# Attention probabilities: scores of four heads at once in four PSUM banks, q and k projected into the misc banks, chunk 0 prepared in the tail

## Chip, core and metric

One NeuronCore of a Trainium2 chip. The metric is the device time of one execution in microseconds; lower is better. TensorE (PE) multiplies into PSUM, VectorE (DVE) and ScalarE (ACT) read PSUM, GpSimd (POOL) works between SBUF tiles, SyncE (SP) issues transfers. Each engine works through its own queue in order; semaphores are the only ties between them.

## What is computed

A transformer block on `x` of 16 sequences x 256 tokens x 128 channels: a layer norm, and on its result both an attention with 16 heads of 8 channels, a relative-position bias and a causal mask, and a mixture of 8 SwiGLU experts with 4 kept per token. Their sum is added to `x`.

```
xn = layernorm(x)
q, k, v = xn @ Wq.T + bq, xn @ Wk.T + bk, xn @ Wv.T + bv      # 16 heads of 8
sim  = q @ k.T + rel_emb[bucket(i - j)] * scale, masked where j > i
attn = softmax(sim) @ v @ Wo.T + bo
w    = softmax over the 4 largest of (xn @ router.T + rb), 0 elsewhere
gate, up = split(xn @ gate_up[e].T + bias); gate = min(gate, 7); up = clip(up, -7, 7)
ffn  = sum_e w[e] * ((up + 1) * gate * sigmoid(1.702 * gate) @ down[e].T + down_bias[e])
out  = x + attn + ffn
```

## The kernel before

Tokens go through in 8 tiles of 512 (two sequences of 256). The mixture is cut into 16 chunks of 128 hidden channels. The order on every engine is written out by hand in a function `body(t, last)` for each engine, and a tile has three stages.

First stage: chunks `AHEAD` to 15 (`AHEAD` is 6, so ten chunks). For each, `gate_up` multiplies gate and up (three matmuls each, with weights and activations split in a high and a low part) into the banks GATE and UP, ACT applies Silu and the biases, DVE clips and multiplies (`clip_up`, `activate`), GpSimd multiplies with the combine weights (`weigh`), and `down` on PE accumulates into the bank Y, nine chunks behind (`LAG`). Beside the chunks run 16 pairs of score maxima (`PAIRS_BESIDE` says how many pairs each chunk has): ACT writes the bias of two heads into a wide pair of banks, PE adds four products of q and k, DVE takes row maxima. The maxima are then transposed and sent by a transfer into a row of q, so that a later product already has them subtracted.

Probabilities: 32 units, four to a group, eight groups; a unit is one head of one sequence, 384 columns of scores. `prob_scores` computes a unit's scores with two matmuls from 32 rows of q and k into one of two banks, S[0] and S[1], in turn. `add_bias` on DVE adds the head's bias and writes `probs`; `exponents` on ACT takes two units at once; `weigh_values` on PE multiplies a group's four units with v into the bank PV, in two halves (`kt`), which stand one behind each half group of scores. Between them PE has five downs, the router, the projections of q (into GATE) and k (into UP) for the next tile, the transposes of combine weights and of heads, and both halves of chunk 0 of the next tile.

Tail: the projection of v, the last downs, `weigh_values` of the last group, transposes and normalising of the heads, chunks 1 to 5 of the next tile, the output projection and the residual.

A class `Bank` holds a PSUM bank with a `full` and a `free` semaphore; `fill` waits until the last contents were read, `read` waits for the fill, `skip` counts a use that another engine waits for. Two banks make each wide tensor: "scores" is S[0] and S[1], "values_misc" is PV and M0. GATE, UP, Y and M1 have banks of their own. SP's queue holds, per tile: the maxima, the combine weights out to memory and back spread over all partitions, six transfers of q and k into rows once the last scores of the tile have been computed, the output.

## Time and profile before

| | |
|---|---|
| median of 3 runs | 633.09 us (627.76 to 636.06) |
| the profiled execution | 630.02 us |
| its span, first to last instruction | 628.0 us |
| PE busy | 586.4 us (93% of the span) |
| DVE busy | 489.8 us (78%) |
| ACT busy | 461.1 us (73%) |
| POOL busy | 224.1 us (36%) |

Busy time of PE counts a matmul from its start to its modelled end, so 93% doesn't mean that PE could do no more. In a timeline row the numbers are the start in the span, the time, the engine, the line of the kernel, the operation with output and inputs, and how many instructions were merged. A row can be preceded by idle time; the engine and line that ended it stand in brackets. The start of the next row tells how long the engine was taken; a row's own time includes the way through the array and may overlap with the next.

### The profile page before, as it was taken

The page shows a single profiled execution, that of the slowest core. Times are in us where ns is not written, and L with a number is a line of the kernel's source. Part 1 is how long each engine was busy: PE and PEld are TensorE (multiplying, and loading weights), DVE is VectorE, ACT ScalarE, POOL GpSimd, SP SyncE. Part 2 cuts the span into 40 slices and gives each one's busy share as a digit, 9 for nine tenths or more (in the row PEclk, how much of TensorE's full clock was granted, in tenths as well). Part 3 has the DMA queues.
Part 4 walks back from the last instruction along what each step waited for, and adds up shares of the span by engine and source line. Part 5 has one row for each costly group of instructions (what it writes and reads, how often), then busy time and mean ns, then how long its engine had stood idle before and what let it go on. Part 6 is the DMA issues. An engine that isn't in the chain of part 4 may idle for free.

```text
span 628.0 us, 10138 instructions
## 1 busy us (share of the span) xinstructions
PE 586.4 (93%) x3596; PEld 349.5 (56%) x3596; DVE 489.8 (78%) x1050; ACT 461.1 (73%) x724; POOL 224.1 (36%) x189
## 2 busy tenths in 40 slices
PE   4889999999999999999999999999999999999996
PEld 3545556555565556655566555656456555665452
DVE  4898886987779867897769978698767987589871
ACT  3767577887777877877777967788777786797661
POOL 5764323533144421443215422343314441044200
PEclk9999999999999999999999999999999999999998
DMA  6850006100250005200061000610034000610000
GB/s 206 273 199 1 3 10 227 51 2 2 95 182 11 4 1 201 86 1 3 1 236 51 3 2 26 218 44 3 2 114 156 1 3 2 217 53 1 3 2 17
DMA packets 27378, 42.56 MB, mean 68 GB/s; under 512 B 2504, under 2 KB 17920, under 8 KB 25152
## 3 DMA queue, kind: packets, MB, share of 16 engines
q1 hardware_dynamic: 27040, 41.77, 19.5%
q8 instruction: 28, 0.46, 0.3%
q14 instruction: 22, 0.18, 0.1%
q10 hardware_dynamic: 288, 0.16, 0.1%
HBM read 26.82 MB, written 2.25 MB: 46 GB/s over the span
## 4 chain that ended last, share of the span: by engine, by line
PE 70%; DVE 17%; issue 7%; ACT 4%; DMA 1%; SPq 0%; POOL 0%; ACTq 0%; DVEq 0%; POOLq 0%
PE y L427 15%; PE scores L459 8%; PE values_misc L471 8%; PE gate L369 5%; DVE row_max L907 4%; PE up L369 4%; PE gate L371 4%; PE gate L370 4%; PE up L371 3%; PE up L370 3%; DVE s_buf L902 3%; DVE u_buf L897 3%; DVE row_max L908 3%; PE values_misc L483 3%; DVE probs L916 2%
## 5 line engine op out<-in xcount | busy, mean ns | idle before, releaser
L1092 POOL TENSOR_TENSOR aw_buf<-s_buf,comb_all 128x512 f32<-128x512 f32 x128 | 167.4, 1308 | 263.4 <-DVE s_buf L902 171.3
L916 DVE TENSOR_TENSOR probs<-scores,bias 128x384 f32<-128x384 f32 x256 | 133.7, 550 | 37.3 <-PE scores L460 34.8
L695 ACT ACTIVATE probs<-probs 128x768 f32<-128x768 f32 x128 | 106.8, 847 | 56.6 <-DVE probs L916 56.5
L427 PE MATMUL y<-aw_buf,dn_t 128*128 128x512 f32 x256 | 141.6, 640 | 0.0
L902 DVE SCALAR_TENSOR_TENSOR s_buf<-s_buf,u_buf 128x512 f32<-128x512 f32 x128 | 105.9, 828 | 4.3
L671 ACT ACTIVATE s_buf<-gate,gate_bias 128x512 f32<-128x512 f32 x128 | 87.8, 686 | 21.8 <-PE gate L371 18.2
L677 ACT ACTIVATE u_buf<-up,up_bias 128x512 f32<-128x512 f32 x128 | 87.7, 685 | 0.6
L897 DVE TENSOR_SCALAR u_buf<-u_buf 128x512 f32<-128x512 f32 x128 | 72.4, 566 | 14.0 <-ACT u_buf L677 14.0
L369 PE MATMUL gate<-xn_hi,gu_lo 128*128 128x512 f32 x128 | 79.1, 618 | 3.8 <-ACT s_buf L671 3.0
L459 PE MATMUL scores<-q_rows,k_rows 32*128 32x256 f32 x256 | 65.9, 381 | 8.1 <-DVE probs L916 6.3
L459 PEld LDWEIGHTS scores<-q_rows,k_rows 32*128 32x128 f32 x256 | 33.8, 182 | 66.6 <-DVE probs L916 34.0
L640 ACT COPY values_misc<-bias 128x768 f32<-128x768 f32 x64 | 51.4, 804 | 24.5 <-DVE row_max L908 21.7
L471 PE MATMUL values_misc<-probs,v_one 128*32 128x256 f32 (+1 forms) x1024 | 66.2, 343 | 0.0
L640 ACT COPY scores<-bias 128x768 f32<-128x768 f32 x64 | 51.5, 804 | 8.3 <-DVE row_max L908 3.7
L907 DVE TENSOR_REDUCE row_max<-values_misc 128x2 f32<-128x512 f32 x64 | 44.1, 688 | 15.0 <-PE values_misc L443 15.0
L369 PE MATMUL up<-xn_hi,gu_lo 128*128 128x512 f32 x128 | 53.8, 421 | 0.7 <-ACT u_buf L677 0.7
L907 DVE TENSOR_REDUCE row_max<-scores 128x2 f32<-128x512 f32 x64 | 43.7, 683 | 9.8 <-PE scores L443 9.8
L427 PEld LDWEIGHTS y<-aw_buf,dn_t 128*128 128x128 f32 x256 | 39.7, 191 | 20.4 <-issue 15.3
L371 PE MATMUL gate<-xn_hi,gu_hi 128*128 128x512 f32 x128 | 50.9, 398 | 0.0
L370 PE MATMUL gate<-xn_lo,gu_hi 128*128 128x512 f32 x128 | 50.8, 397 | 0.0
L371 PE MATMUL up<-xn_hi,gu_hi 128*128 128x512 f32 x128 | 50.4, 394 | 0.0
L370 PE MATMUL up<-xn_lo,gu_hi 128*128 128x512 f32 x128 | 50.1, 391 | 0.0
(113 smaller groups left out, 818.3 us busy)
## 6 DMA issues: line engine op xcount, KB each, us to landing
comb_all<-comb_dram SPq DMA_DIRECT2D x16, 1024.0 KB, 5.8
q_rows<-qk_hi SPq DMA_DIRECT2D x16, 256.0 KB, 4.2
k_rows<-qk_hi SPq DMA_DIRECT2D x16, 256.0 KB, 4.2
x_in<-in_x SPq DMA_DIRECT2D x8, 256.0 KB, 3.2
probs<-in_gu_t SPq DMA_DIRECT2D x8, 256.0 KB, 5.3
bias<-dist_dram SPq DMA_DIRECT2D x4, 512.0 KB, 6.1
q_rows<-qk_lo SPq DMA_DIRECT2D x8, 256.0 KB, 4.2
k_rows<-qk_lo SPq DMA_DIRECT2D x8, 256.0 KB, 4.3
```

The lines of the kernel that those rows point to most:

```text
L369: nc.tensor.matmul(dst, lo, rhs_hi, start=True, stop=False)
L370: nc.tensor.matmul(dst, hi, rhs_lo, start=False, stop=False)
L371: return nc.tensor.matmul(dst, hi, rhs_hi, start=False, stop=True)
L427: nc.tensor.matmul(Y.ps[:], dn_t[:, k, :], aw_buf[:, k % AW_SLOTS, :], start=False, stop=False).then_inc(slot_free, 1)
L459: nc.tensor.matmul(s.ps[:, 0:SEQ], k[:, P:SEQ], q, start=True, stop=True)
L471: mm = nc.tensor.matmul(PV.ps[32 * r:32 * r + 32, kt * P:256], v_one[:, 2 * (1 - b) + 1 - kt, h * (HD + 1):h * (HD + 1) + 32], p[:, 256 * ...
L640: nc.scalar.copy(wide[w][:, :, 0:384], bias[:, h:h + 5:4, :]).then_inc(seeded[w], 1)
L695: nc.scalar.activation(p, p, ACT.Exp).then_inc(probs_ready, 1)
L902: nc.vector.scalar_tensor_tensor(s, s, CLIP, u, ALU.min, ALU.mult).then_inc(act_ready, 1)
L907: nc.vector.tensor_reduce(row_max[:, 2 * b + 1, h:h + 5:4], wide[w][:, :, 0:SEQ], AX.X, ALU.max)
L916: nc.vector.tensor_tensor(probs[:, u % P_SLOTS, :], s.ps[:, 0:384], bias[:, h, :], ALU.add).then_inc(s.free, 1)
L1092: nc.gpsimd.tensor_tensor(aw_buf[:, k % AW_SLOTS, :], s_buf[:, k % SU_SLOTS, :], comb_all[:, k // 2, :], ALU.mult).then_inc(weighted, 1)
```

## The change

S[0] becomes both banks of "scores" and S[1] both banks of GATE and UP. `prob_scores` takes two units at a time into the two banks of one of them: four matmuls, two row groups, one signal; a group's four units are issued one behind the other. `add_bias` takes both units in one instruction of 768 columns. `weigh_values` takes both halves at once. q is projected into M1 and k into M0, one group apart, each copied and split by itself. Chunk 0 moves from the probabilities to the start of the tail, `AHEAD` falls to 5, so that chunk 5 joins the first stage with one pair of maxima taken from chunk 14. Two downs move from the tail into the probabilities, and the projection of v moves ahead of the seventh weighing. DVE's router arithmetic, row statistics and normalising keep their order and stand behind other adds.

The constants, the banks and PE's program:

```diff
-AHEAD = 6
+AHEAD = 5
-PAIRS_BESIDE = (1, 1, 1, 2, 2, 2, 2, 2, 2, 1)
+PAIRS_BESIDE = (1, 1, 1, 1, 2, 2, 2, 2, 2, 1, 1)
...
-        GATE = Bank("gate")
-        UP = Bank("up")
+        gate_up_ps = ctx.enter_context(nc.psum_tensor("gate_up", [P, 2, 512], F32))
+        GATE = Bank("gate", ps=gate_up_ps[:, 0, :])
+        UP = Bank("up", ps=gate_up_ps[:, 1, :])
-        S = [Bank("scores0", ps=wide[0][:, 0, :]), Bank("scores1", start=1, ps=wide[0][:, 1, :])]
+        S = [Bank("scores0", ps=wide[0]), Bank("scores1", ps=gate_up_ps)]
...
             def prob_scores(u, b, r, g):
-                s = S[u % 2]
+                s = S[u // 2 % 2]
                 pr.fill(s)
-                rows = slice(32 * r, 32 * r + 32)
-                q, k = q_rows[rows, g, b * SEQ:(b + 1) * SEQ], k_rows[rows, g, (1 - b) * SEQ:(2 - b) * SEQ]
-                nc.tensor.matmul(s.ps[:, 0:SEQ], k[:, P:SEQ], q, start=True, stop=True)
-                nc.tensor.matmul(s.ps[:, SEQ:SEQ + P], k[:, 0:P], q[:, P:SEQ], start=False, stop=True,
-                                 skip_group_check=True).then_inc(s.full, 1)
+                for k0, q0, c0, c1 in ((P, 0, 0, SEQ), (0, P, SEQ, SEQ + P)):
+                    for i in range(2):
+                        rows = slice(32 * (r + i), 32 * (r + i) + 32)
+                        q, k = q_rows[rows, g, b * SEQ + q0:(b + 1) * SEQ], k_rows[rows, g, (1 - b) * SEQ + k0:(1 - b) * SEQ + k0 + P]
+                        mm = nc.tensor.matmul(s.ps[:, i, c0:c1], k, q, start=(k0 == P), stop=True, skip_group_check=(k0 == 0))
+                mm.then_inc(s.full, 1)
...
+                for b in (GATE, UP):
+                    pe.wait_ge(b.free, pr.released(b))
                 for grp in range(8):
                     if grp % 4 == 0:
                         pe.wait_ge(max_loaded[grp // 4], max_n[grp // 4].step())
-                    first, second = units(4 * grp, 4 * grp + 2), units(4 * grp + 2, 4 * grp + 4)
-                    for u in first:
+                    for u in units(4 * grp, 4 * grp + 4):
                         prob_scores(*u)
-                    if grp >= 2:
-                        weigh_values(grp - 2, 1)
-                    if grp in (0, 1, 3, 4):
-                        down(next(late))
-                    if not last:
-                        if grp == 2:
-                            project_q()
-                        if grp == 5:
-                            transpose_combine()
-                        if grp == 7:
-                            gate_up_half(0, 1)
-                    for u in second:
-                        prob_scores(*u)
-                    if grp >= 1:
-                        weigh_values(grp - 1, 0)
                     if grp == 0:
                         down(next(late))
+                    if grp == 2 and not last:
+                        project_q(M1)
+                    if grp == 3 and not last:
+                        project_k(M0)
+                    if grp < 6 or last and grp == 6:
+                        down(next(late))
+                    if grp == 1 and not last:
+                        router()
+                    if grp == 7 and not last:
+                        project_v()
+                    if grp:
+                        weigh_values(grp - 1)
                     if grp == 5:
+                        if not last:
+                            transpose_combine()
                         transpose_heads(0)
                     if grp == 6:
                         transpose_heads(1)
-                    if not last:
-                        if grp == 1:
-                            router()
-                        if grp == 2:
-                            project_k()
-                        if grp == 4:
-                            gate_up_half(0, 0)
-                weigh_values(6, 1)
-                if not last:
-                    project_v()
-                down(next(late))
-                weigh_values(7, 0)
-                weigh_values(7, 1)
-                down(next(late))
+                if not last:
+                    pe.wait_ge(S[1].free, pr.released(S[1]))
+                    gate_up(0)
+                weigh_values(7)
+                for k in late:
+                    down(k)
+                if not last:
+                    gate_up_half(1, 0)
                 transpose_heads(2)
                 if not last:
-                    gate_up(1)
+                    gate_up_half(1, 1)
                 transpose_attn(0)
                 transpose_heads(3)
```

On ACT:

```diff
                     if grp == 2 and not last:
-                        copy_qk()
+                        copy_qk(0, M1)
                     if grp == 3 and not last:
                         router_exp()
+                    if grp == 4 and not last:
+                        copy_qk(1, M0)
...
                 if not last:
                     load_table(ACT.Silu)
+                    gate_half(0)
                 copy_heads(7)
                 if not last:
+                    up_half(0)
+                    gate_up(1)
                     pr.skip(M1)
-                    gate_up(0)
                 copy_attn(0)
```

On DVE:

```diff
-                nc.vector.tensor_tensor(probs[:, u % P_SLOTS, :], s.ps[:, 0:384], bias[:, h, :], ALU.add).then_inc(s.free, 1)
+                nc.vector.tensor_tensor(probs[:, u % P_SLOTS:u % P_SLOTS + 2, :], s.ps[:, :, 0:384], bias[:, h:h + 5:4, :],
+                                        ALU.add).then_inc(s.free, 1)
...
-                        if u == 27:
+                        if u == 26:
                             normalise()
-                    if u == 25:
+                    if u == 24:
                         norm_heads(0)
-                    if u == 29:
+                    if u == 28:
                         norm_heads(1)
```

The rest of the diff follows from these: counts in the queues of SP, DVE and GpSimd, and `weigh_values` without its `kt`.

## Rows read from the trace of the kernel before

**Rows 1.** The page, part 4: the chain that ended last, by engine.

```profile
PE 70%; DVE 17%; issue 7%; ACT 4%; DMA 1%; SPq 0%; POOL 0%; ACTq 0%; DVEq 0%; POOLq 0%
```

**Rows 2.** Windows, tile 3's probabilities: us; busy PE, PEld, DVE, ACT, POOL; clock.

```profile
290.64:317.54 26.90, 25.44 (x204) 13.85 (x203) 21.59 (x60) 19.66 (x33) 7.66 (x7) 1.00 0.02 8
```

**Rows 3.** Groups by line and shape: busy, mean ns; idle before, its releaser.

```profile
L916 DVE TENSOR_TENSOR probs<-scores,bias 128x384 f32<-128x384 f32 x256 | 133.7, 550 | 37.3 <-PE scores L460 34.8 <-issue 0.2
...
L459 PE MATMUL scores<-q_rows,k_rows 32*128 32x256 f32 x256 | 65.9, 381 | 8.1 <-DVE probs L916 6.3
...
L907 DVE TENSOR_REDUCE row_max<-values_misc 128x2 f32<-128x512 f32 x64 | 44.1, 688 | 15.0 <-PE values_misc L443 15.0
```

**Rows 4.** Waits, summed: us in total, times, longest.

```profile
PE misc L409 <- DVE combine L883: 3.7, 7, 0.6
```

**Rows 5.** PE's timeline in tile 3's probabilities (start, us, engine, line, operation).

```profile
290.64 0.39 PE L459 MATMUL scores<-q_rows,k_rows 32*128 32x256 f32 x2
...
291.02 1.12 PE L427 MATMUL y<-aw_buf,dn_t 128*128 128x512 f32 x2
...
298.55 0.42 PE L471 MATMUL values_misc<-probs,v_one 128*32 128x128 f32 x8
298.91 0.50 PE L369 MATMUL gate<-xn_hi,wqk_lo 128*128 128x512 f32 x1
...
300.20 0.64 PE L471 MATMUL values_misc<-probs,v_one 128*32 128x256 f32 x8
300.77 0.50 PE L369 MATMUL up<-xn_hi,wqk_lo 128*128 128x512 f32 x1
...
316.05 0.50 PE L369 MATMUL up<-xn_hi,gu_lo 128*128 128x512 f32 x1
...
316.94 0.38 PE L459 MATMUL scores<-q_rows,k_rows 32*128 32x256 f32 x1
...
317.54 0.86 PE L471 MATMUL values_misc<-probs,v_one 128*32 128x256 f32 x16
318.33 1.16 PE L402 MATMUL misc<-wv,xn_rev 128*128 128x128 f32 x8
```

**Rows 6.** PE's timeline in tile 3's first stage: two pairs of score maxima.

```profile
281.55 0.39 PE L443 MATMUL values_misc<-k_rows,q_rows 31*128 31x256 f32 x2
281.57 0.38 PE L443 MATMUL scores<-k_rows,q_rows 31*128 31x256 f32 x2
...
281.94 1.12 PE L427 MATMUL y<-aw_buf,dn_t 128*128 128x512 f32 x2
```

**Rows 7.** DVE's timeline in tile 3's probabilities.

```profile
290.64 1.64 DVE L902 SCALAR_TENSOR_TENSOR s_buf<-s_buf,u_buf 128x512 f32<-128x512 f32 x1
...
313.66 0.25 DVE L921 RECIPROCAL recip<-values_misc 128x16 f32<-128x16 f32 x1
...
314.15 1.01 DVE L916 TENSOR_TENSOR probs<-scores,bias 128x384 f32<-128x384 f32 x2
315.07 1.11 DVE L830 TENSOR_SCALAR xn<-x_in,mean_var,rstd 128x128 f32<-128x128 f32 x4
```

**Rows 8.** PE's timeline in tile 3's first stage: two consecutive chunks begin.

```profile
263.08 0.50 PE L369 MATMUL gate<-xn_hi,gu_lo 128*128 128x512 f32 x1
...
265.04 0.50 PE L369 MATMUL gate<-xn_hi,gu_lo 128*128 128x512 f32 x1
```

**Rows 9.** GpSimd's timeline in tile 3.

```profile
304.27 2.50 POOL L1083 TENSOR_TENSOR qk_lo<-qk,qk_hi 128x512 fp32r<-128x512 f32 x2 [9.40 <-ACT qk_hi L652]
...
312.56 1.01 POOL L1071 TENSOR_TENSOR rstd<-var_eps,minus_half 128x4 f32<-128x4 f32 x1 [5.23 <-DVE var_eps L825]
```

**Rows 10.** SP's queue in tile 3.

```profile
317.68 1.24 SPq L309 DMA_DIRECT2D q_rows<-qk_hi  x2
```

**Rows 11.** Windows of 1 us in the last tile; clock after the engines.

```profile
611.00:612.00 1.00, 0.99 (x4) 0.93 (x4) 0.97 (x4) 0.58 (x2) 0.00 (x0) 0.56 0.00 0
...
617.00:618.00 1.00, 1.00 (x6) 0.50 (x3) 0.00 (x0) 0.37 (x1) 0.00 (x0) 0.53 0.00 0
```

More of the change, by code:

```diff
@@ L200, in units @@
         def units(first, last):
-            return [(u, u // 16, u % 4, u % 16 // 4) for u in range(first, last)]
+            return [(u, u // 16, u % 4, u % 16 // 4) for u in range(first, last, 2)]
         def first_chunk(t):
@@ L290, in store_combine @@
             def store_combine():
-                pr.wait(M1.free, pr.skip(M1))
+                pr.wait(M1.free, pr.skip(M1, 2))
                 if weighted_n.now() > 0:
@@ L338, in body @@
                     for b in range(2):
-                        pr.wait(S[b].full, pr.skip(S[b], 16))
+                        pr.wait(S[b].full, pr.skip(S[b], 8))
                     load_rows()
@@ L343, in body @@
                 pr.skip(M1, 2)
-                pr.wait(M0.free, pr.skip(M0, 7 if not last else 5))
+                pr.wait(M0.free, pr.skip(M0, 8 if not last else 5))
                 sp.dma_start(out_view[t], x_res[:]).then_inc(stored, 16)
@@ L429, in open_banks @@
             def open_banks(*banks):
-                for b in banks:
-                    mm = nc.tensor.matmul(b.ps[:, 0:384], gu_hi[:, 0:P], xn_hi[:, 0:384], start=True, stop=True)
+                for ps in banks:
+                    mm = nc.tensor.matmul(ps[:, 0:384], gu_hi[:, 0:P], xn_hi[:, 0:384], start=True, stop=True)
                 mm.then_inc(opened, 1)
@@ new lines, in prob_scores, with weigh_values @@
+                mm.then_inc(s.full, 1)
+            def weigh_values(grp):
+                b, g = divmod(grp, 4)
+                pr.fill(PV)
+                pe.wait_ge(probs_ready, probs_n.step(2))
+                for kt in range(2):
+                    for r in range(4):
+                        h, p = 4 * r + g, probs[:, (4 * grp + r) % P_SLOTS, :]
+                        mm = nc.tensor.matmul(PV.ps[32 * r:32 * r + 32, kt * P:256],
+                                              v_one[:, 2 * (1 - b) + 1 - kt, h * (HD + 1):h * (HD + 1) + 32],
+                                              p[:, 256 * kt:256 + 128 * kt],
+                                              start=(kt == 0), stop=(kt == 1), tile_position=(0, 32 * r))
+                mm.then_inc(PV.full, 1)
+                freed["heads", grp] = pr.released(PV)
@@ L508, in _ @@
             pr.fill(S[0])
[L509 to L511 removed]
+            nc.tensor.matmul(S[0].ps[0:HEADS, 0, 0:SPAN], rel[:], onehot, start=True, stop=True).then_inc(S[0].full, 1)
+            for i, (semaphore, n) in enumerate(((Y.free, 1), (slot_free, AW_SLOTS), (PV.free, 1))):
                 nc.tensor.matmul(PV.ps[0:HEADS, 4 * i:4 * i + 4], rel[:], onehot[:, 0:4], start=True, stop=True).then_inc(semaphore, n)
@@ L689, in exponents @@
             def exponents(u):
-                for s in S:
-                    pr.skip(s)
-                    act.wait_ge(s.free, pr.released(s))
+                s = S[u // 2 % 2]
+                pr.skip(s)
+                act.wait_ge(s.free, pr.released(s))
                 p = probs[:, u % P_SLOTS:u % P_SLOTS + 2, :]
@@ L787, in body @@
                     gate_up(4)
-                    gate_up(5)
             for t in range(N):
```

118 lines of the change are left out of this document (42 added, 76 removed).

## Prediction

> **What bounds the kernel now.** The chain of work that ended last comes first: PE holds 70% of it and DVE 17% [rows 1], so time is gained where PE waits or works badly, not where ACT or GpSimd idle. The reader then cuts one middle tile (tile 3; the tiles repeat) into three stages on PE's timeline: chunks 6 to 15 with the score maxima, the probabilities, and a tail with chunks 1 to 5 and the output. In the probabilities, from 290.64 to 317.54, PE shows as busy for 25.44 of 26.90 us and DVE for 21.59, at full clock [rows 2]. That busy share misleads: a score block's rows start when its first unit may start, and the block stretches while the second bank is still being drained. So the groups with the releasers come next. DVE's add of the bias (550 ns for 384 columns, 256 times) is preceded by 37.3 us of idle, 34.8 of it until PE's scores; PE's scores are preceded by 8.1 us of idle, most of it until that same add [rows 3]. Each of the two engines waits for the other, two banks apart. PE also stands 0.53 us per tile (3.7 over 7) for the combine weights [rows 4].
>
> **The change part by part**, per tile, on PE's path.
>
> Score blocks. A block of two units costs 0.38 us when both banks are free (290.64 to 291.02). The sixteen blocks of tile 3, each from its first matmul to the next work on PE, add up to 8.10 us (the first 290.64 to 291.02, the last 316.94 to 317.54; 16 blocks) [rows 5]. The new block holds four units in four row groups, in the order that the score maxima already use. There, eight matmuls of two pairs run side by side: they start at 281.55 and 281.57 and the next work follows at 281.94, 0.39 us [rows 6]. Eight such blocks are 3.12 us, so 4.98 us go, if what a late bank costs is counted apart as waiting. With them goes the old idle, 1.01 us (8.1 over 8 tiles) plus the 0.53 for the combine weights, which are asked for later behind an extra down: 1.54 us.
>
> Waiting that comes instead. A wide add has 768 columns. By the slope between 384 columns (550 ns) and the 512 of a reduction (688 ns) [rows 3] it lasts 0.96 us; two adds in a row end 1.01 us after the first starts, so one follows another after 0.46 us, and a wide one after 0.46 + 0.41 = 0.88 (an estimate from these rows). DVE thus saves just 0.04 us a pair. At the start DVE is held until 292.28 by the last activation of chunk 15, which takes 1.64 us [rows 7], so the two wide adds of group 0 end 2.6 and 3.5 us after 290.64. PE is back after one block and two downs of at most 1.12 each [rows 5], 2.6, and gets its second pair out 0.9 to 1.0 late; I take 1.0. At the end `gate_up(0)` must wait for the last add, since the gate and up banks are now score banks. From the first scores of group 6 DVE has four wide adds (3.52), two `norm_heads` (313.66 to 314.15: 0.49 each) and `normalise` (1.11) [rows 7], 5.6 us from 0.4 on, so it ends at 6.0. PE meanwhile has two blocks (0.78), two weighings (1.58), `project_v` (at most 1.16 [rows 5]) and four transposes (taken as half of that to all of it), 4.1 to 4.7. It waits 1.3 to 1.9; I take 1.6, `gate_up(0)`, `weigh_values(7)` and everything in the tail queued behind it. In the middle groups, where router arithmetic and row statistics stand between two adds, I take 0.9, between nothing and the 1.9 of the end. Together 3.5; bounds 1.5 (as much as now) and 5.5.
>
> Weighing in one go. Halves cost 0.36 (298.55 to 298.91) and 0.57 (300.20 to 300.77), both together 0.79 (317.54 to 318.33) [rows 5]. Seven groups were split: 7 x 0.14 = 0.98 us go.
>
> Chunk 0 and chunk 5. The two halves of chunk 0 leave the probabilities: 2 x 0.89 (316.05 to 316.94) [rows 5] = 1.78 us. In the tail chunk 0 takes the place of chunk 5, nothing. Chunk 5 with one pair of maxima joins the first stage, where a chunk with one pair takes 1.96 us (263.08 to 265.04) [rows 8]; the pair it brings is taken from chunk 14, worth 0.2 to 0.39 us as two took 0.39 [rows 6]. That stage grows by 1.66 (1.6 to 1.96). In the tail ACT now loads its table before the first gate half and DVE copies v before the first activation; PE's own work covers most, and I add 0.4 (0 to 1.0).
>
> Moved at no price: two downs go from tail to probabilities and `project_v` one place forward, all still in PE's queue. q and k through the two misc banks issue the same matmuls and copies; the copies of k come one group later on ACT and on GpSimd's queue, with `xn_rev` and `rstd` behind them, which GpSimd's long idle hides (304.27 to 306.8 for both differences, then nothing until 312.56 [rows 9]). If that cover goes, rival three begins. SP's six loads of q and k rows wait for the last score block; it issues the first at 317.68 [rows 10], with the whole tail still to come before a chunk reads them, so a move of 2 us either way hides. The counts in its queue change, not its order.
>
> **Sum.** Probabilities and tail: -4.98 - 1.54 - 0.98 - 1.78 + 3.5 + 0.4 = -5.4 us. First stage +1.66. Net -3.7 per tile, for tiles 0 to 6 with the first stage of tiles 1 to 7: -26. The last tile has blocks, weighing and waits, but neither projections nor chunk 0; I take -4 (0 to -8). The profiled execution, 630.0 us with a span of 628.0, becomes 600. The median of the runs shown lies 0.5% above it, so 603 us is predicted.
>
> **A rule that speaks against it.** PE's block gets twice as dense while DVE's drain stays as long, and the row for the add shows DVE waiting for PE, not PE for DVE, in most of its idle [rows 3]. The Trainium skill, TensorEngine Tiling (Array Packing), Performance Considerations, says that tiling speeds up TensorE but not the evacuation of PSUM, which may become the bottleneck. By that rule the 4.98 us would mostly return as waiting, which is the first rival; by the row it should not, since the drain has slack today.
>
> **Rivals.** One, the drain sets the pace: every late bank costs PE as much as at the end, and waits reach 5.5 us. For: about 19 us of DVE work per tile remain (21.59 less the held activation and sixteen times 0.04), and group 6 has three more things than adds. Against: DVE idles 5 of 26.9 us now [rows 2]. Net -1.7 per tile and -2 at the end: 616 on the profiled run, 619.
>
> Two, the clock. In the last tile, where the probabilities have no projections and no chunk 0 between them, the granted clock was halved to 1.2 GHz from 611 to about 617.5 us [rows 11], after a stretch of narrow matmuls with short idle moments on PE. Such a stretch now ends the probabilities of every tile, from the down of group 5 to `gate_up(0)`, without the half chunk that stood in it. About 6.4 us at half speed lose 3.2 us of work; once in each of seven tiles that is 22 us: 625. Against: `project_v` and whole weighings stand in it, and the middle tiles' probabilities kept the full clock [rows 2]. The Trainium skill, TensorE: Matmul & The Clock Gate, A second HAM failure mode, tells of PE idling briefly while it cycles through PSUM banks until the clock drops; no middle tile shows that so far.
>
> Three, slower: `normalise` in front of the last two adds. It needs `rstd`, which GpSimd makes after the difference of k (1.25 us), `xn_rev` and 1.0 us of its own [rows 9], and that difference now comes one group later. With adds 28 and 30 queued behind `normalise` on DVE, and `gate_up(0)` behind add 30, each us of delay is a us per tile. It decides from 3.7 us of delay per tile on; at 6.5, ACT's copies of k falling behind two further groups, it gives 7 x 2.8 - 2 = +18, 651 us. Against: `rstd` waits 5 us for its input today, not for the queue.
>
> **How the numbers follow.** Forecast 0.60 (589 to 613 by its bounds), drain 0.15 (619), clock 0.17 (613 to 629, as few or all tiles fall), slower 0.05, the rest anything. The low end 589 is the forecast with no more waiting than today; the high end 627 takes in the drain and most of the clock. A measurement of this kernel tells about 2% from no change, that is 620 and 646: faster has the forecast, most of the drain and half of the clock, 0.78; same 0.16; slower 0.06.
>
> **What will show it.** Score blocks of four units near 0.39 us where both slots are free, and about 0.76 where split; wide adds at 0.96 us; weighing rows of sixteen at 0.79; PE idle before `gate_up(0)` with the add as releaser, 1.3 to 1.9 us; the clock at full in windows around it; `normalise` released by the add before it and not by GpSimd; the step from tile to tile 3.7 us shorter. The prediction is wrong if the wide add lasts well over 1 us, if the blocks don't run four abreast, if the tail waits for ACT's table, or if the clock falls in middle tiles.

## The result, and the profile after

| | before | after |
|---|---|---|
| median | 633.09 us (5 runs, 627.76 to 636.06) | 605.21 us (5 runs, 604.49 to 606.89) |
| the profiled execution | 630.02 us | 605.21 us |
| its span | 628.0 us | 603.3 us |

The ratio is 0.9575, 95% interval 0.9524 to 0.9626. The forecast was 603 us.

The page of the kernel after, part 4, the chain that ended last by engine. PE's 70% has become 49% and DVE's 17% has become 33% [rows 1]: the chain now changes over to DVE where PE waits for an add.

```profile
PE 49%; DVE 33%; issue 9%; ACT 8%; DMA 0%; POOL 0%; DVEq 0%; ACTq 0%; POOLq 0%
```

Part 5 of the same page, the add in its two slots (busy, mean ns; idle before). It answers to the 550 ns and the 37.3 us of [rows 3]: 768 columns take 950 and 946 ns, and DVE's idle in front of them is 31.6 us, nearly all of it until PE's scores.

```profile
L907 DVE TENSOR_TENSOR probs<-scores,bias 128x768 f32<-128x768 f32 x64 | 60.8, 950 | 31.6 <-PE scores L463 31.5
...
L907 DVE TENSOR_TENSOR probs<-gate_up,bias 128x768 f32<-128x768 f32 x64 | 60.6, 946 | 0.0
```

PE's timeline of the kernel after, tile 3's probabilities, and of its tail the only wait and the start of chunk 5 (start, us, engine, line, operation; idle before it and its releaser in brackets). It answers to [rows 5].

```profile
279.00 0.39 PE L463 MATMUL scores<-q_rows,k_rows 32*128 32x256 f32 x2
...
279.39 1.98 PE L428 MATMUL y<-aw_buf,dn_t 128*128 128x512 f32 x4
281.56 0.44 PE L463 MATMUL scores<-q_rows,k_rows 32*128 32x256 f32 x4 [0.19 <-DVE probs L907]
282.43 0.44 PE L463 MATMUL gate_up<-q_rows,k_rows 32*128 32x256 f32 x4 [0.42 <-DVE probs L907]
...
284.65 0.86 PE L474 MATMUL values_misc<-probs,v_one 128*32 128x256 f32 x16
285.43 0.39 PE L463 MATMUL scores<-q_rows,k_rows 32*128 32x256 f32 x2
...
285.82 0.50 PE L370 MATMUL misc<-xn_hi,wqk_lo 128*128 128x512 f32 x1
...
293.53 0.44 PE L463 MATMUL scores<-q_rows,k_rows 32*128 32x256 f32 x4
294.80 0.44 PE L463 MATMUL gate_up<-q_rows,k_rows 32*128 32x256 f32 x4 [0.83 <-DVE probs L907]
295.17 1.12 PE L428 MATMUL y<-aw_buf,dn_t 128*128 128x512 f32 x2
...
298.83 0.86 PE L474 MATMUL values_misc<-probs,v_one 128*32 128x256 f32 x16 [0.39 <-ACT heads_t L693]
300.04 0.66 PE L485 MATMUL values_misc<-ident,heads_t 128*128 128x128 f32 x4 [0.35 <-DVE attn L915]
300.62 0.44 PE L463 MATMUL scores<-q_rows,k_rows 32*128 32x256 f32 x4
...
301.27 1.16 PE L403 MATMUL misc<-wv,xn_rev 128*128 128x128 f32 x8
302.36 0.86 PE L474 MATMUL values_misc<-probs,v_one 128*32 128x256 f32 x16
304.15 0.50 PE L370 MATMUL gate_up<-xn_hi,gu_lo 128*128 128x512 f32 x1 [0.93 <-DVE probs L907]
...
309.99 0.65 PE L485 MATMUL values_misc<-ident,heads_t 128*128 128x128 f32 x4 [0.30 <-DVE attn L915]
...
316.38 0.47 PE L370 MATMUL gate_up<-xn_hi,gu_lo 128*128 128x512 f32 x1
```

Two kinds of block are to be seen. Where both slots are free, four units take 0.39 us (279.00 to 279.39, 285.43 to 285.82); five of the eight blocks are of this kind. Where one slot is late, the block stretches: 1.24 us in group 1 (281.56 to 282.80), 1.64 in group 5 (293.53 to 295.17), 0.65 in group 7 (300.62 to 301.27). Of the seven brackets four name the add on DVE, two DVE's head norm, and one ACT's copy of the heads.

DVE's timeline beside it, answering to [rows 7]: the last activation of chunk 15, the first adds, and `normalise`.

```profile
278.99 1.65 DVE L893 SCALAR_TENSOR_TENSOR s_buf<-s_buf,u_buf 128x512 f32<-128x512 f32 x1
280.56 0.95 DVE L907 TENSOR_TENSOR probs<-scores,bias 128x768 f32<-128x768 f32 x1
281.43 0.94 DVE L907 TENSOR_TENSOR probs<-gate_up,bias 128x768 f32<-128x768 f32 x1
...
299.90 0.95 DVE L907 TENSOR_TENSOR probs<-gate_up,bias 128x768 f32<-128x768 f32 x1
300.76 1.11 DVE L821 TENSOR_SCALAR xn<-x_in,mean_var,rstd 128x128 f32<-128x128 f32 x4
```

One wide add follows another after 0.87 us (280.56 to 281.43). GpSimd's timeline, answering to [rows 9], shows what stands ahead of `rstd`:

```profile
297.13 1.28 POOL L1065 TENSOR_TENSOR qk_lo<-qk,qk_hi 128x512 fp32r<-128x512 f32 x1 [5.62 <-ACT qk_hi L641]
298.36 0.61 POOL L1060 COPY xn_rev<-xn_t 128x512 f32<-128x512 f32 x1
298.93 1.01 POOL L1053 TENSOR_TENSOR rstd<-var_eps,minus_half 128x4 f32<-128x4 f32 x1
```

Windows of the kernel after (us; busy PE, PEld, DVE, ACT, POOL; clock, DMA share, GB/s): tile 3's probabilities, beside [rows 2], and a stretch of the first stage that follows.

```profile
279.00:304.15 25.15, 22.03 (x225) 12.68 (x225) 21.36 (x45) 19.78 (x34) 7.71 (x7) 1.00 0.10 22
...
334.00:336.00 2.00, 2.00 (x5) 1.23 (x4) 1.46 (x4) 1.15 (x2) 0.42 (x1) 0.50 0.03 8
```

The probabilities kept the full clock, but the first stage behind them didn't: the granted clock went to 0.50, the 1.2 GHz level.

**Where the 24.7 us of span went.** Tile 0's first score block starts 1.96 us earlier (68.09 before, 66.13 after), which is a clock fall at 44 to 48 us of the execution before that this one doesn't have. From there to the first score block of tile 7 it is 519.52 and 500.14 us, so -19.38; from there to the end 40.39 and 37.03, so -3.36. A middle tile at full clock takes 71.05 us (tile 1, 136.53 to 207.58) where it took 74.41 (tile 3, 290.64 to 365.05), -3.36. Three of the seven tiles lost 1.5 to 1.6 us each to the clock: the first stage behind tile 3 took 33.77 us instead of 32.13, the one behind tile 6 33.31 instead of the 31.69 of e4, a kernel below with the same stage, and tile 5's scores took 23.39 instead of 21.90. Without these 4.7 us the seven tiles would have given -24.1.

### The profile page after: what moved, and what is told of

The parts are those of the page before. It is cut to its first block, busy times and chain, and to the rows that moved or that the text cites. A ratio compares the mean times of both kernels' runs of the same rounds, so it can differ in the third digit from the quotient of the medians.

```text
span 603.3 us, 9893 instructions
## 1 busy us (share of the span) xinstructions
PE 543.6 (90%) x3594; PEld 333.4 (55%) x3594; DVE 480.5 (80%) x922; ACT 456.9 (76%) x724; POOL 224.8 (37%) x189
## 4 chain that ended last, share of the span: by engine, by line
PE 49%; DVE 33%; issue 9%; ACT 8%; DMA 0%; POOL 0%; DVEq 0%; ACTq 0%; POOLq 0%
PE y L428 11%; DVE probs L907 10%; PE gate_up L370 6%; PE gate_up L372 6%; PE gate_up L371 6%; DVE u_buf L888 5%; DVE row_max L898 4%; DVE s_buf L893 4%; PE values_misc L474 4%; DVE row_max L899 3%; PE values_misc L444 2%; PE scores L444 2%; PE values_misc L485 2%; PE scores L463 2%; DVE xn L821 2%
## 5 line engine op out<-in xcount | busy, mean ns | idle before, releaser
L370 PE MATMUL gate_up<-xn_hi,gu_lo 128*128 128x512 f32 x256 | 132.4, 517 | 9.0 <-DVE probs L907 5.9
L660 ACT ACTIVATE s_buf<-gate_up,gate_bias 128x512 f32<-128x512 f32 x128 | 87.8, 686 | 23.5 <-PE gate_up L372 21.9
L372 PE MATMUL gate_up<-xn_hi,gu_hi 128*128 128x512 f32 x256 | 101.4, 396 | 0.0
L371 PE MATMUL gate_up<-xn_lo,gu_hi 128*128 128x512 f32 x256 | 101.1, 395 | 0.0
L666 ACT ACTIVATE u_buf<-gate_up,up_bias 128x512 f32<-128x512 f32 x128 | 87.8, 686 | 2.9 <-PE gate_up L372 2.9
L907 DVE TENSOR_TENSOR probs<-scores,bias 128x768 f32<-128x768 f32 x64 | 60.8, 950 | 31.6 <-PE scores L463 31.5
L370 PEld LDWEIGHTS gate_up<-xn_hi,gu_lo 128*128 128x128 f32 x256 | 48.8, 190 | 39.5 <-issue 12.0
L907 DVE TENSOR_TENSOR probs<-gate_up,bias 128x768 f32<-128x768 f32 x64 | 60.6, 946 | 0.0
L371 PEld LDWEIGHTS gate_up<-xn_lo,gu_hi 128*128 128x128 f32 x256 | 48.9, 191 | 18.5 <-issue 13.7
L372 PEld LDWEIGHTS gate_up<-xn_hi,gu_hi 128*128 128x128 f32 x256 | 48.6, 190 | 11.4
```

What stands on the lines that cost most here:

```text
L370: nc.tensor.matmul(dst, lo, rhs_hi, start=True, stop=False)
L371: nc.tensor.matmul(dst, hi, rhs_lo, start=False, stop=False)
L372: return nc.tensor.matmul(dst, hi, rhs_hi, start=False, stop=True)
L660: nc.scalar.activation(s_buf[:, k % SU_SLOTS, :], GATE.ps[:], ACT.Silu, bias=gate_bias[:, col:col + 1], scale=ALPHA).then_inc(GATE.free, 1)
L907: nc.vector.tensor_tensor(probs[:, u % P_SLOTS:u % P_SLOTS + 2, :], s.ps[:, :, 0:384], bias[:, h:h + 5:4, :], ALU.add).then_inc(s.free, 1)
```

## The experiments

Ratios are to the kernel before, run on the same chip. "Tile" is the step from a tile's first score block to the next tile's, in a middle tile at full clock, worked out from PE's timelines; "falls" counts, over tiles 0 to 6 of the profiled execution, the tiles with the clock at 0.5 in their probabilities and in the first stage behind them. One such fall costs 1.3 to 3.0 us in the kernels with the new probabilities and two slots. Undisturbed tiles of one execution differ by up to 0.4 us (tile 2 of after takes 71.42), so small differences below are also given tile against tile.

| kernel | median us | ratio, interval | tile us | falls: probabilities, first stage |
|---|---|---|---|---|
| before | 633.09 | 1 | 74.41 | 0, 0 |
| after | 605.21 | 0.9575 [0.9524, 0.9626] | 71.05 | 1, 2 |
| e1_before_weigh_once | 641.28 | 1.015 [1.0061, 1.024] | 74.71 | 3, 0 |
| e2_blocks_of_two | 610.09 | 0.9646 [0.9583, 0.9709] | 71.46 | 0, 3 |
| e3_one_slot | 656.57 | 1.0372 [1.0298, 1.0446] | none | 6, 3 |
| e8_narrow_adds | 606.7 | 0.9582 [0.9508, 0.9657] | 71.65 | 0, 1 |
| e4_normalise_late | 601.84 | 0.957 [0.9498, 0.9641] | 69.97 | 1, 4 |
| e5_statistics_late | 595.4 | 0.9472 [0.9398, 0.9545] | 69.43 | 1, 2 |
| e6_maxima_first | 600.36 | 0.954 [0.9468, 0.9613] | 70.84 | 1, 0 |
| e7_chunk5_in_tail | 601.9 | 0.958 [0.9494, 0.9667] | 70.96 | 0, 0 |
| e9_all_three | 590.9 | 0.9307 [0.9237, 0.9376] | 69.27 | 3, 0 |
| e10_late_and_tail | 590.96 | 0.9321 [0.9219, 0.9422] | 69.40 | 2, 0 |
| e11_all_four | 587.62 | 0.9261 [0.9195, 0.9328] | 68.93 | 1, 0 |
| e12_heads_after_chunk | 595.51 | 0.9327 [0.9254, 0.9401] | 69.11 | 4, 0 |

The first four of these (e1, e2, e3, e8) ran on one chip, e4 to e7 on another, e9 to e11 on a third, e12 on a fourth, so medians of different groups are compared by the ratio alone. The ratio is firm to about 1% only: the kernel before itself ran from 625.5 to 644.5 us over these groups, as its own clock fell more or less often. Where tile and ratio disagree, the tile is the firmer measure of an edit.

### What each part of the change is worth

**Weighing in one go, in the kernel before.**

```diff
-                    if grp >= 2:
-                        weigh_values(grp - 2, 1)
...
                     if grp >= 1:
-                        weigh_values(grp - 1, 0)
+                        weigh_values(grp - 1)
...
```

> The kernel before with one part of the change alone: a group's values are weighed in one go, behind the second half group of scores. The sum of the forecast: seven groups x 0.14 us = 0.98 per tile, eight tiles, -8 us, ratio 0.988. Rival: PE only comes earlier to a bank that DVE has not drained, and the time returns as waiting; ratio 1.00.

641.28 us, a ratio of 1.015 with an interval from 1.0061 to 1.024: above both theories, and whether it is 2% slower is unclear. A tile at full clock takes 0.3 us more, 2.4 us over eight tiles; in the profiled execution most of the rest lies in three tiles whose probabilities lost the clock. PE's timeline of this kernel in tile 3 shows the saved matmul time come back as waiting:

```profile
299.57 0.38 PE L459 MATMUL scores<-q_rows,k_rows 32*128 32x256 f32 x1 [0.66 <-DVE probs L911]
...
317.00 0.60 PE L409 MATMUL misc<-ident,combine 128*8 128x128 f32 x4 [0.90 <-DVE combine L878]
...
320.44 0.38 PE L459 MATMUL scores<-q_rows,k_rows 32*128 32x256 f32 x1 [0.65 <-DVE probs L911]
```

Of such waits the kernel before has, in the same tile, the first (0.66) and 0.55 for the combine weights, and not the third. So the 0.98 us are PE work that DVE's order gives back unless something else moves too. Of the terms of the sum this one can't be cashed alone.

**Four units abreast, undone: two and two, in the same two slots.**

```diff
-                    for u in units(4 * grp, 4 * grp + 4):
-                        prob_scores(*u)
+                    prob_scores(*units(4 * grp, 4 * grp + 4)[0])
...
+                    prob_scores(*units(4 * grp, 4 * grp + 4)[1])
                     if grp:
                         weigh_values(grp - 1)
```

> The changed kernel with each block of four units cut in two: the second pair of scores goes out behind the downs, projections and router of its group, ahead of the weighing. Slots, wide adds and all the rest stay. If density of the blocks and waiting were sized right: five blocks that ran whole cost 0.37 us more each (+1.85 per tile), and most of the 2.3 us that second pairs wait in groups 1 and 5 is hidden (-1.5 or so), net +0.4 per tile, 608 us, ratio 0.961 to the kernel before. If four abreast is the gain: +1.85 per tile, 620 us, 0.98. If only the second slot counts and density nothing: -2 per tile, 590 us, 0.935.

610.09 us; a tile 0.41 us more (0.36 to 0.41, tile against tile), as expected. Putting a group's two pairs side by side is a small part of the gain.

**One slot: the same, and both pairs through S[0].**

```diff
-                s = S[u // 2 % 2]
+                s = S[0]
...
-                    pe.wait_ge(S[1].free, pr.released(S[1]))
                     gate_up(0)
```

> As blocks of two, but all pairs in the two banks of the first slot, so that gate and up hold no scores and chunk 0 need not wait for the last add. If the second slot is what lets PE go on: every pair waits for the add of the pair before, 0.95 us and two hand-offs, with 0.8 to 1.05 us of PE's work between, 0.3 to 0.8 us of waiting per pair, 5 to 10 us per tile, 645 to 680 us. If the slot is not needed, since work between the pairs covers the add: within 1% of the blocks of two.

656.57 us, slower than before the change. Tile 0, the only one at full clock, takes 42.01 us from its first score block to the next tile's first maximum, where the kernel with two and two in two slots takes 39.05: 2.96 us for the second slot. In the other six the clock fell during the probabilities and the same stretch took 44.8 to 46.1. The largest sum of waits for the add in this kernel (PEld loads PE's weights; us in total, times, longest):

```profile
PEld scores L462 <- DVE probs L905: 69.6, 83, 1.6
```

The gate and up banks as a second slot are what the change lives on. With one slot, PE writes a pair and waits until DVE has read it, and in this kernel the clock fell to 1.2 GHz for part of that stage in six tiles of seven.

**The wide add, undone: two adds of 384 columns per slot.**

```diff
-                nc.vector.tensor_tensor(probs[:, u % P_SLOTS:u % P_SLOTS + 2, :], s.ps[:, :, 0:384], bias[:, h:h + 5:4, :],
-                                        ALU.add).then_inc(s.free, 1)
+                for i in range(2):
+                    add = nc.vector.tensor_tensor(probs[:, u % P_SLOTS + i, :], s.ps[:, i, 0:384], bias[:, h + 4 * i, :], ALU.add)
+                add.then_inc(s.free, 1)
```

> The changed kernel with two adds of 384 columns in place of each wide one, the bank pair freed by the second. The forecast takes 0.04 us per pair for the wide add: at most 0.6 us per tile, +2 to +5 us, 607 to 610, ratio 0.960 to 0.965. Rival: the wide add itself is a main part of the gain (0.2 us per pair, an instruction's fixed time): +3 us per tile, 629 us, 0.995.

606.7 us; a tile 0.60 us more (0.23 to 0.66, tile against tile). DVE's timeline of this kernel shows two narrow adds together, and the next two 0.93 us later, 0.06 more than a wide one:

```profile
283.98 1.01 DVE L908 TENSOR_TENSOR probs<-scores,bias 128x384 f32<-128x384 f32 x2
284.91 1.00 DVE L908 TENSOR_TENSOR probs<-gate_up,bias 128x384 f32<-128x384 f32 x2
```

Sixteen times 0.06 is 1.0 us of DVE a tile (0.04 a pair was forecast), of which some 0.6 reaches the path.

**Chunk 5 back into the tail.**

```diff
-AHEAD = 5
-PAIRS_BESIDE = (1, 1, 1, 1, 2, 2, 2, 2, 2, 1, 1)
+AHEAD = 6
+PAIRS_BESIDE = (1, 1, 1, 2, 2, 2, 2, 2, 2, 1)
...
```

> The changed kernel with chunk 5 back in the tail and the pairs of maxima as before (six chunks prepared). By the rows, the tail grows by 1.4 to 1.5 us and the first stage loses 1.87: -0.4 per tile, -3 us, ratio 0.952; the shift to the first stage would have been worth nothing by itself. Rival: it pays, since ACT and DVE cover chunk 5 better beside the maxima: +3 us or more, ratio over 0.962.

601.9 us, a ratio of 0.958 and so the same as after, between the two theories. The first stage is back at 30.24 us, and the probabilities with the tail take 40.72 instead of 38.92: 1.80 more there, 1.89 less here, nothing together. But no middle tile lost the clock.

### Where the remaining waits come from

**`normalise` and the second head norm behind the last adds.**

```diff
-                        if u == 26:
-                            normalise()
...
-                    if u == 28:
-                        norm_heads(1)
+                norm_heads(1)
+                if t + 2 < N:
+                    normalise()
```

> The changed kernel with two things of DVE moved behind the last add of the tile: the second norm_heads and normalise of the tile after next. If gate_up(0) waits for that add because of what stands before it on DVE (1.01 us of idle in tile 3, and 0.26 in the block of group 7): 1.0 to 1.5 us per tile less, tiles 0 to 6, -7 to -10 us, 595 to 598, ratio 0.943. Rival: ACT's exponents and table load take over as the last wait, or transposes wait for the later norm: 0 to -2 us.

601.84 us, a ratio of 0.957 where 0.943 was expected. The wait ahead of `gate_up(0)` is gone: in this kernel's PE timeline chunk 0 follows the weighing after 0.79 us with no idle.

```profile
378.43 0.86 PE L474 MATMUL values_misc<-probs,v_one 128*32 128x256 f32 x16
379.22 0.50 PE L370 MATMUL gate_up<-xn_hi,gu_lo 128*128 128x512 f32 x1
```

A tile at full clock is 1.1 us shorter, as expected. Yet the median gained less: the clock fell in the first stages behind tiles 0 to 3 and in tile 1's probabilities, five falls where after had three. Whether the edit brought the two more isn't shown.

**Row statistics late as well.**

```diff
-                        if u == 16:
+                        if u == 22:
                             row_stats()
-                        if u == 18:
+                        if u == 24:
                             mean_variance()
...
```

> As before, with the row statistics of the tile after next moved too, from between the adds of group 4 to behind those of groups 5 and 6. If the second pair of group 5 waits 0.83 us for an add that stands behind them: another 0.8 to 1.2 us per tile, six tiles, -5 to -7 us more, about 590, ratio 0.933. Rival: the wait moves to the statistics' new place, in front of the adds of group 6: no difference to the run before.

595.4 us, a ratio of 0.9472 where 0.933 was expected; a tile 69.43, 0.54 us below e4 instead of 0.8 to 1.2, and 1.62 below after. With the statistics away from between the adds of group 5, that block shrinks: the same tile's PE timeline has it from 291.73 to 292.63, 0.90 us where it was 1.64.

```profile
291.73 0.44 PE L463 MATMUL scores<-q_rows,k_rows 32*128 32x256 f32 x4
292.25 0.45 PE L463 MATMUL gate_up<-q_rows,k_rows 32*128 32x256 f32 x4
292.63 1.13 PE L428 MATMUL y<-aw_buf,dn_t 128*128 128x512 f32 x2
```

Part of the gain came back behind it: at the transposes of group 6 PE waits 0.62 us for DVE's head norm, where e4 waits 0.36. So of the waits in the middle and at the end 1.6 us a tile were the order of DVE's small work and not the rate of its adds; the rest is still there.

Tile 6 says the same without an edit. It has no row statistics and no `normalise`, since no tile is left to prepare, and from its first score block to the next maxima it takes 37.57 us in the kernel after where tile 1 takes 38.92. In e5 the two are close (37.04 and 37.31), as they were in the kernel before (43.93 and 44.13).

**The late maxima ahead of the held activation.** In the kernel after, PE stands three times in the last chunks of the first stage. Its timeline there, up to the clock fall:

```profile
327.10 0.39 PE L444 MATMUL values_misc<-k_rows,q_rows 31*128 31x256 f32 x2 [0.53 <-ACT values_misc L630]
...
331.48 0.44 PE L444 MATMUL scores<-k_rows,q_rows 31*128 31x256 f32 x4 [0.80 <-ACT scores L630]
332.41 0.44 PE L444 MATMUL values_misc<-k_rows,q_rows 31*128 31x256 f32 x4 [0.49 <-ACT values_misc L630]
332.78 1.90 PE L428 MATMUL y<-aw_buf,dn_t 128*128 128x512 f32 x2
333.70 1.42 PE L370 MATMUL gate_up<-xn_hi,gu_lo 128*128 128x512 f32 x1
```

Two downs take 1.90 us instead of 1.12, and the next matmul 1.42 instead of 0.50. ACT's copies of the bias wait for DVE's maxima, and these stand behind an activation that takes 1.64 us, where the one before took 0.69. DVE's timeline of the same stretch:

```profile
326.95 0.69 DVE L893 SCALAR_TENSOR_TENSOR s_buf<-s_buf,u_buf 128x512 f32<-128x512 f32 x1
...
328.01 1.64 DVE L893 SCALAR_TENSOR_TENSOR s_buf<-s_buf,u_buf 128x512 f32<-128x512 f32 x1
```

And GpSimd's:

```profile
325.35 1.28 POOL L1074 TENSOR_TENSOR aw_buf<-s_buf,comb_all 128x512 f32<-128x512 f32 x1 [1.09 <-DVE s_buf L893]
327.72 1.38 POOL L1074 TENSOR_TENSOR aw_buf<-s_buf,comb_all 128x512 f32<-128x512 f32 x1 [1.09 <-DVE s_buf L893]
```

The short one begins after GpSimd's multiply has ended (326.63), the long one 0.29 us into the next, which ends at 329.10. The edit takes one chunk's maxima ahead of that activation:

```diff
-                    for j in pairs[:1] if t == 0 or len(pairs) == 1 else ():
+                    early = t == 0 or len(pairs) == 1 or k == LAG
+                    for j in pairs[:1] if early else ():
                         reduce_max(*j)
...
```

> The changed kernel with one order changed on DVE in the first stage: at chunk 9, the first with two pairs of maxima, the first pair's row maxima are taken ahead of clip_up and activate, as at the chunks before. In tile 4 ACT waits 2.38 us there for those maxima, behind an activate that GpSimd's multiply holds to 1.64 us, PE then stands 0.80 and 0.49, and the clock falls to 1.2 GHz in three of the tiles. Theory: the waits go (1 to 1.3 us per tile) and with them the fall (some 1.5 us in three tiles): -9 to -13 us, 592 to 596, ratio 0.938. Rival: the held activate delays something else by as much and the clock still falls: within 3 us of 605.

600.36 us, a ratio of 0.954, between the two theories. A tile at full clock gains 0.2 us only; PE then waits 0.54 and 0.78 us there, instead of three times. No first stage lost the clock; but only two of the three falls of after were in that stage, and this kernel had one of 3.0 us in tile 3's probabilities.

### Together

> Everything of the changed kernel with the normalise, the second head norm and the row statistics moved behind the adds, and with the late maxima ahead of the held activate. Theory, that the two edits remove two different losses (waits at the end of the probabilities; the short idles in the first stage after which the clock falls): an undisturbed tile at 69.2 us (69.43 less 0.2), no clock fall in the first stage, so 7 x 0.2 and two or three falls of 1.6 us off the kernel with the late statistics: a ratio to the kernel before of about 0.940. Rival, that a fall only moves to another place when its idle is filled: the same undisturbed tile, still two or three falls, ratio 0.945 to 0.950.

> The normalise, the second head norm and the row statistics behind the adds, and chunk 5 prepared in the tail as well (six chunks ahead). The shift of chunk 5 alone gave the same undisturbed tile and no clock fall in any middle tile. Theory, that the late statistics are worth 1.6 us a tile wherever chunk 5 stands, and that the shorter first stage has no falls: a tile of 69.3 us, ratio about 0.940. Rival, that the longer tail takes from the late DVE work what it gave: a tile of 70.5 or more, ratio 0.952 or more.

> All of it: late normalise and statistics, maxima first, chunk 5 in the tail. If the gains add, a tile of 69.1 us without clock falls, ratio 0.938; if the maxima no longer matter once the first stage begins at chunk 6, the same as the kernel with the late statistics and chunk 5 in the tail, within 2 us.

The gains add in the tile: late statistics with maxima first give 69.27 us, with chunk 5 in the tail 69.40, all four 68.93. The ratios are 0.9307, 0.9321 and 0.9261; the last lies 3% below the kernel after, and its interval (0.9195 to 0.9328) doesn't touch that one's. That e9 lies below its 0.940 isn't the edits' doing alone. Between the profiled executions of e5 and e9 there are 4.4 us, of which 1.5 lie ahead of tile 0, where e5 had a clock fall, and 1.7 in the last tile, where e9 kept the clock for longer; the seven tiles between gave 1.3. The kernel before was also slower beside e9 to e11 (a median of 635.9 us) than beside e5 (630.2). The first stages had no fall, as the theory said. The rival had its point too: in the probabilities they came, in three, two and one tile. Kernel e9's tile 1 shows one (windows of 2 us, columns as above), with PE busy throughout:

```profile
140.00:142.00 2.00, 2.00 (x25) 1.44 (x23) 0.31 (x1) 1.17 (x2) 0.00 (x0) 0.76 0.04 8
142.00:144.00 2.00, 2.00 (x19) 1.49 (x12) 1.07 (x3) 0.45 (x2) 0.00 (x0) 0.50 0.00 0
```

**The heads' transposes behind chunk 0.** A last try at the waits of groups 6 and 7, on the kernel with all four edits.

```diff
-                    if grp == 6:
-                        transpose_heads(1)
                 if not last:
                     pe.wait_ge(S[1].free, pr.released(S[1]))
                     gate_up(0)
+                transpose_heads(1)
```

> The kernel with all four edits, and PE's transposes of the second quarter of heads moved from behind the weighing of group 6 to behind chunk 0. There PE waited 0.62 us for the first head norm, which stands on DVE between two adds and two steps of the row statistics. If that wait is PE's own loss, it goes: 0.6 us a tile, 68.3 instead of 68.93, and over eight tiles a ratio about 0.007 lower, 0.919. Rival: what was waited for there is then waited for at the last score blocks (their adds follow the same DVE queue), or the second head norm, now later on DVE, holds up the later transposes in the tail: no gain, 0.926 or more.

The rival was right: 595.51 us, a ratio of 0.9327, and a tile at full clock 0.18 us longer than without the move. The 0.62 us at the transposes went, and PE waited 1.10 us for an add instead:

```profile
297.72 0.44 PE L463 MATMUL scores<-q_rows,k_rows 32*128 32x256 f32 x4
299.27 0.44 PE L463 MATMUL gate_up<-q_rows,k_rows 32*128 32x256 f32 x4 [1.10 <-DVE probs L909]
299.64 1.67 PE L403 MATMUL misc<-wv,xn_rev 128*128 128x128 f32 x8
```

`project_v` then takes 1.67 us where it took 1.16: in tiles 1, 3 and 5 the clock fell at this place, 22 us into the tile, and windows show it at 0.53 and 0.62 from 300 to 304. The 1.10 us follow the same DVE work as before, met a few instructions later on PE.

## Why the prediction was right, and where its sizes were off

**The direction and the mechanism.** Right in the main. DVE didn't become the bound: at 21.36 us of 25.15 it still idles before its adds until PE's scores. In the prediction's terms, blocks and waits together went from 9.64 us a tile (8.10 and 1.54) to 7.57 (3.12 and 4.45), 2.1 of the 3.36 gained; weighing comes next (0.98), and chunks 0 and 5 together gave nothing (-1.78 and +1.88). The Trainium skill, TensorEngine Tiling (Array Packing), Performance Considerations, says that tiling speeds up TensorE but not the evacuation of PSUM, which may become the bottleneck. About half of that shows here: of the 4.98 us that the blocks were to save, 2.9 came back as waiting (4.45 now, 1.54 before), most of it for DVE. But 2.0 of the 4.98 had been waiting already, since the old blocks' 8.10 us are sixteen times 0.38 and 2.0 of stretching; counted alike, waiting went from 3.6 to 4.45. And e4 and e5 take 1.6 of it away with the adds unchanged, so here the order of the queue counted as well as the rate of evacuation. No run undid the new places of chunk 0 or of the projections alone, so their terms are worked out from rows and not shown.

**Score blocks.** 0.39 us where both slots are free: right, in five of eight. Where split they took 0.65 to 1.64, not 0.76.

**The adds.** 0.95 us and a spacing of 0.87, forecast 0.96 and 0.88. Right.

**Weighing in one go.** A row of sixteen takes 0.78 us up to the next (284.65 to 285.43), forecast 0.79: right as PE's work. That the 0.98 us are a gain by themselves is refuted by e1.

**Waiting that comes instead.** This term was mis-sized: 3.5 forecast, 4.45 in tile 3. The start gave 1.04 (0.19 and, in the stretched block of group 1, 0.85), as forecast 1.0. The middle gave 1.25, all of it in group 5, for an add that stands behind the row statistics; forecast 0.9. The end gave 2.16 for 1.6: the 0.93 at `gate_up(0)`, released by the add as said, but below the 1.3 to 1.9, plus 0.08 of issue; and 1.15 before it that the prediction had not asked for, at the weighing of group 6 (0.46, for ACT's copy of the heads), at the transposes (0.43, for DVE's head norm) and in the last block (0.26). In adding up PE's work against DVE's the prediction let PE run freely to `gate_up(0)`; it had other banks to wait for on the way. The last experiment shows that such a wait, removed at one place, can appear at the next; the one at `gate_up(0)` did go, with e4.

**Tail.** Probabilities and tail together went from 42.60 us (290.64 to 333.24, where chunk 6 begins) to 37.38 (279.00 to 316.38, where chunk 5 begins), -5.2 for -5.4. With the waits 0.95 too small, the tail by subtraction gave back 0.4 where 0.4 was to be added. PE's only wait in that tail is 0.30 us for DVE's head norm (309.99); none is for ACT. No experiment took ACT's table by itself; it stands on the chain that ended last, and what it costs stays open. In the kernel before, the tail ends where chunk 6 begins:

```profile
333.24 0.47 PE L369 MATMUL gate<-xn_hi,gu_lo 128*128 128x512 f32 x1 [0.25 <-ACT s_buf L671]
```

**First stage.** +1.88 us (30.25 to 32.13), forecast +1.66 within 1.6 to 1.96. That chunk 5's move is neutral together with the tail is shown by e7.

**Moved at no price.** Right: PE's timeline of the next first stage has no wait for a transfer, only the three for ACT that stand above.

**Rival three.** It didn't come, but was nearer than the prediction said. The 5.23 us that GpSimd waited for `var_eps` [rows 9] are gone: `rstd` now follows `xn_rev` and the difference of k without a gap, and ends at 299.94, 0.82 us before `normalise` begins.

**Rival two, the clock.** It fell, and not where the prediction put it. In the stretch from group 5 to `gate_up(0)` it held in tiles 0 to 6 of the kernel after, in spite of four waits there. It fell in the first stage, and in tile 5 some 5.7 us into the probabilities: three middle tiles, 1.5 to 1.6 us each, where the rival put 3.2 us on up to seven. A fall in a middle tile was one of the prediction's own signs of being wrong, and here the forecast held since the falls cost 4.7 us in all, less than its range is wide. The place that it feared was not harmless either: in the last experiment, with one wait of 1.10 us in that stretch, the clock fell there in tiles 1, 3 and 5. The prediction read the old fall as ending about 617.5 us; by its second row of [rows 11], 0.53 from 617 to 618, it lasted to nearly 618, a little longer than the 6.4 us taken. The Trainium skill, TensorE: Matmul & The Clock Gate, A second HAM failure mode, tells of short idling between groups of matmuls that makes the clock go up and down; the rows agree in part. Idles of 0.80 and 0.49 us stand before 332.78, but the same stage has the same three idles behind every tile, within 0.04 us, and behind tiles 0, 1, 2, 4 and 5 it ran at full clock.

**The sum.** On the profiled execution 600 us were forecast, 605.2 measured: 24.8 of 30 us gained. Of the missing 5.2, the clock falls in three middle tiles are 4.7, against which stands the fall at 44 to 48 us of before that went (1.96). A tile at full clock gave -3.36 for -3.7, over seven tiles with the shorter last one -24.1 for -26; the last tile -3.36 for -4. That the median came within 0.4% of 603 is partly luck: 3 us of it are the 0.5% that were added for the median of the kernel before, and the one after had its profiled execution at the median. The range's upper end, 613, isn't what its bound of 5.5 us of waiting gives (seven times 2.0 above 603, so 617); nothing hung on it.

## What to carry to other kernels

When two engines hand banks to each other, count the banks before the instructions: here a second slot was worth 3 us a tile (in the one tile where the clock held), four units abreast 0.4 and a wide instruction about 0.6. Work between two drains can cost what it delays on the other side, so try it behind the last drain; and a wait removed at one instruction can show up at the next that follows the same queue, as in the last experiment. Where one clock fall costs as much as the edit gains, compare the undisturbed tiles of the traces and count the falls, not the medians alone.

## What the runs showed of the hardware

**Where the clock falls.** Of the 42 first stages in the six kernels that have chunk 5 in that stage and the late maxima behind the held activation (after, e2, e3, e8, e4, e5), 15 lost the clock; of the 42 in the six kernels that changed one of these (e6, e7, e9 to e12), none. The idle was not all gone there: e7 still waits 0.59 and 0.49 us in a row, e6 0.54 and 0.78 farther apart. In after, e4 to e6 and e9 to e11 the falls of the probabilities come 5.4 to 5.9 us behind the first score block, after waits of 0.19 and 0.42 us. Kernel e9 has these two waits in tiles 1 and 2 alike, before the same matmuls, and lost the clock in tile 1 alone. What tells the two apart stays open here.

**The last tile.** In the kernel after the clock was at 0.5 from 589 us to the end, in e9 it held to the end of PE's work: 37.03 and 33.31 us from the first score block to the end, with scores of 19.03 and 19.02. Not all of that is the clock. Before the last weighing, up to which the clock held in both, PE waits 0.49 us longer in after (its row, then e9's), where the second head norm stands between the adds; e5, which has it behind them, waits 1.47 us as e9 does:

```profile
589.03 1.51 PE L474 MATMUL values_misc<-probs,v_one 128*32 128x256 f32 x16 [1.96 <-ACT heads_t L693]
...
576.86 0.86 PE L474 MATMUL values_misc<-probs,v_one 128*32 128x256 f32 x16 [1.47 <-ACT heads_t L693]
```

From this row to the end it is 14.3 and 11.05 us. So the clock is worth 3.2 us in this one tile, about as much as the whole change gave a middle tile.

**DVE held by GpSimd.** The same activation took 0.69 us and, begun during GpSimd's multiply, 1.64: as long as that multiply still ran (1.09) and some 0.55 more. The Trainium skill, SBUF — State Buffer, Who interferes with whom, says that a DVE instruction with two inputs in SBUF contends with a GpSimd instruction that reads SBUF, and that the shared pair of ports is an exclusive lock. These rows agree: the activation ended 0.55 us after the multiply, a little less than its 0.69 us alone.
